# Gathering an eighth of layer 0's source rows in earlier stages, and 128-column products in layer 0

### What does this kernel compute?

```python
# layer 0, per edge (dst = receivers, src = senders)
indicator = heaviside((bins[None, :-1] - d) * (d - bins[None, 1:]), 0.0)   # 32 bins
h = relu(d @ mlp_w1 + mlp_b1)                       # 1 -> 64
mlp = relu(h @ mlp_w2 + mlp_b2)                     # 64 -> 32
iw, mw = normalize_edges(indicator, dst), normalize_edges(mlp, dst)
edge_pds = power(abs(a * nodes[dst] - (1 - a) * nodes[src]), b)
gathered = segment_sum(hstack((iw, mw)) * edge_pds, dst)
out = relu(nodes @ gamma_self_w + gathered @ gamma_gathered_w + gamma_gathered_b)
# layer 2
w = edge_softmax(edge_weight, dst)
for _ in range(3):
    x = segment_sum(w[:, None] * x[src], dst)
```

### What was edited?

In `flat_weights` GpSimd gathers the last unit of each of trips 0 to 19, 80 gathers in all; in `place_windows` it gathers the last unit of trips 20 to 51, 36 gathers ahead of that stage's own 26 and 92 behind them. Each stage then stores its rows to a table in DRAM, and waits for that. `place_steps` moves ahead of both, since the gathers need its source numbers. In layer 0's edges GpSimd gathers 7 of the 8 units of a trip, and SyncE loads the eighth from the table. PE's MLP product and its product with the receivers' rows are each 128 columns wide, the further columns being zeros, and VectorE and ScalarE read the first 64 or 32 columns of each group of 128.

```diff
@@ -36,6 +36,7 @@
 L0_SLOTS = 8
+EARLY_FIRST = 20
 PAD_NODE = NPAD - 1
@@ -189,6 +190,30 @@
+def early_rows(nc, m, ctx, tag, lo, hi):
+
+    rows = ctx.enter_context(nc.sbuf_tensor(tag + "early_rows", [P, hi - lo, UNIT * D], fp32))
+    idx = ctx.enter_context(nc.sbuf_tensor(tag + "early_idx", [P, hi - lo, UNIT], i32))
+    return rows, idx
+
+
+def early_idx(nc, m, idx, lo, hi):
+    steps = m.srcS[:, 0:STEPS].rearrange("p (t s) -> p t s", s=ITER)
+    return nc.scalar.copy(idx[:, :, :], steps[:, lo:hi, ITER - UNIT:])
+
+
+def gather_early(nc, m, rows, idx, trips, sem):
+    for t in trips:
+        for k in range(UNIT):
+            nc.gpsimd.indirect_dma_start(rows[:, t, k * D:(k + 1) * D], None, m.x,
+                                         bass.IndirectOffsetOnAxis(ap=idx[:, t, k:k + 1], axis=0)).then_inc(sem, 16)
+
+
+def store_early(nc, m, sp, rows, lo, hi, s_rows, s_out):
+    sp.wait_ge(s_rows, 16 * UNIT * (hi - lo))
+    sp.dma_start(m.d_early[lo * P:hi * P, :].rearrange("(t p) w -> p t w", p=P), rows[:, :, :]).then_inc(s_out, 16)
+
+
 def flat_weights(nc, m):
@@ -206,6 +231,8 @@
                                        "carry_column", "exp_argument", "exp", "table", "table_out"))
+        early, idx = early_rows(nc, m, ctx, "fw_", 0, EARLY_FIRST)
+        s_idx, s_early, s_early_out = (m.sem("fw_" + n) for n in ("early_idx", "early_rows", "early_out"))
         run = lambda off: m.dst_flat[off:off + STEPS * P].rearrange("(p s) -> p s", p=P)
@@ -262,8 +289,15 @@
+        @block.gpsimd
+        def _(pool):
+            pool.wait_ge(s_idx, 1)
+            nc.gpsimd.nop(nofuse=True)
+            gather_early(nc, m, early, idx, range(EARLY_FIRST), s_early)
+
         @block.scalar
         def _(act):
+            early_idx(nc, m, idx, 0, EARLY_FIRST).then_inc(s_idx, 1)
             act.wait_ge(s_arg, 1)
@@ -289,7 +323,9 @@
                          table[:, :, :, :].rearrange("p i f e -> p (i f e)")).then_inc(s_out, 16)
+            store_early(nc, m, sp, early, 0, EARLY_FIRST, s_early, s_early_out)
             sp.wait_ge(s_out, 16)
+            sp.wait_ge(s_early_out, 16)
@@ -333,6 +369,8 @@
                                        "fields_copied", "tables_out"))
+        early, idx = early_rows(nc, m, ctx, "pw_", EARLY_FIRST, TRIPS)
+        s_idx, s_early, s_early_out = (m.sem("pw_" + n) for n in ("early_idx", "early_rows", "early_out"))
         edges_in = [m.sem(f"pw_edges_in{a}") for a in range(WCHUNKS // 2)]
@@ -446,6 +484,7 @@
         def _(act):
+            early_idx(nc, m, idx, EARLY_FIRST, TRIPS).then_inc(s_idx, 1)
             for j in range(WCHUNKS):
@@ -453,11 +492,17 @@
         def _(pool):
+            FIRST = 9
+            pool.wait_ge(s_idx, 1)
+            nc.gpsimd.nop(nofuse=True)
+            gather_early(nc, m, early, idx, range(FIRST), s_early)
             pool.wait_ge(s_tile, 1)
+            nc.gpsimd.nop(nofuse=True)
             for j in range(WCHUNKS):
...
                                              ).then_inc(edges_in[j // 2], 16)
+            gather_early(nc, m, early, idx, range(FIRST, TRIPS - EARLY_FIRST), s_early)
@@ -485,7 +530,9 @@
             sp.dma_start(m.d_acttab.rearrange("(r u) -> r u", r=WROWS), whole(act_tab)).then_inc(s_q, 16)
+            store_early(nc, m, sp, early, EARLY_FIRST, TRIPS, s_early, s_early_out)
             sp.wait_ge(s_q, 16 * 5)
+            sp.wait_ge(s_early_out, 16)
@@ -931,10 +978,10 @@
-def gather_rows(nc, m, pool, idx, g, cols, table, s_staged, gathered):
+def gather_rows(nc, m, pool, idx, g, cols, table, s_staged, gathered, units=UNITS):
     with nc.gpsimd.Fori(0, TRIPS) as trip:
-        for q in range(UNITS):
+        for q in range(units):
             pool.wait_ge(s_staged, done(trip * UNITS + q))
@@ -1088,8 +1135,9 @@
                 nc.vector.scalar_tensor_tensor(
-                    diff[:, unit.parity, :], g[:, unit.slot, :, :].rearrange("p k w -> p (k w)"),
-                    m.na[:, 0:1], m.ps[unit.parity][2][:, 0:UNIT * D], ALU.mult, ALU.add).then_inc(s_diff, 1)
+                    diff[:, unit.parity, :].rearrange("p (k d) -> p k d", d=D), g[:, unit.slot, :, :],
+                    m.na[:, 0:1], m.ps[unit.parity][2][:, :].rearrange("p (k w) -> p k w", w=P)[:, :, 0:D],
+                    ALU.mult, ALU.add).then_inc(s_diff, 1)
@@ -1147,7 +1195,7 @@
                 for k in range(UNIT):
-                    last = nc.tensor.matmul(m.ps[unit.parity][1][:, k * BINS:(k + 1) * BINS],
+                    last = nc.tensor.matmul(m.ps[unit.parity][1][:, k * P:(k + 1) * P],
                                             hid[:, unit.parity, k * P:(k + 1) * P], m.w2b[:, :],
@@ -1157,9 +1205,9 @@
                 for k in range(UNIT):
-                    last = nc.tensor.matmul(m.ps[unit.parity][2][:, k * D:(k + 1) * D],
+                    last = nc.tensor.matmul(m.ps[unit.parity][2][:, k * P:(k + 1) * P],
                                             ohT[:, unit.parity, k * P:(k + 1) * P],
-                                            m.xb[:, bass.ds(offsets[k], D)], start=True, stop=True)
+                                            m.xb[:, bass.ds(offsets[k], P)], start=True, stop=True)
                 last.then_inc(s_hd, 1)
@@ -1202,7 +1250,7 @@
                     val[:, unit.slot % L0_SLOTS, :, BINS:D],
-                    m.ps[unit.parity][1][:, 0:UNIT * BINS].rearrange("p (k w) -> p k w", w=BINS),
+                    m.ps[unit.parity][1][:, :].rearrange("p (k w) -> p k w", w=P)[:, :, 0:BINS],
                     ACT.Relu).then_inc(s_mlp, 1)
@@ -1236,18 +1284,25 @@
         def _(pool):
-            gather_rows(nc, m, pool, idx, g, D, m.x, s_staged, gathered)
+            gather_rows(nc, m, pool, idx, g, D, m.x, s_staged, gathered, UNITS - 1)
...
         def _(sp):
+            def distances(trip, j):
+                n = trip * UNITS + j
+                sp.wait_ge(s_hc, done(n, 4))
+                sp.dma_start(dist[:, j % 4, :],
+                             m.d_ew[:, bass.ds(n * UNIT * P, UNIT * P)].to_broadcast([D, UNIT * P])
+                             ).then_inc(came[j % 4], 16)
+
             with nc.sync.Fori(0, TRIPS) as trip:
                 for j in range(UNITS):
-                    n = trip * UNITS + j
-
-                    sp.wait_ge(s_hc, done(n, 4))
-                    sp.dma_start(dist[:, j % 4, :],
-                                 m.d_ew[:, bass.ds(n * UNIT * P, UNIT * P)].to_broadcast([D, UNIT * P])
-                                 ).then_inc(came[j % 4], 16)
+                    distances(trip, j)
+                    if j == UNITS - 1:
+                        sp.wait_ge(s_staged, done(trip * UNITS + j))
+                        for k in range(UNIT):
+                            sp.dma_start(g[:, j, k, :], m.d_early[bass.ds(trip * P, P), k * D:(k + 1) * D]
+                                         ).then_inc(gathered[j], 16)
@@ -1354,8 +1409,8 @@
             sp.dma_start(m.b1[:, :], m.L0_gnn_mlp_b1.rearrange("(d o) -> d o", o=1)).then_inc(s_in, 16)
-            sp.dma_start(m.w2b[0:D, :], m.L0_gnn_mlp_w2).then_inc(s_in, 16)
-            sp.dma_start(m.w2b[D:D + 1, :], m.L0_gnn_mlp_b2.rearrange("(o d) -> o d", o=1)).then_inc(s_in, 16)
+            sp.dma_start(m.w2b[0:D, 0:BINS], m.L0_gnn_mlp_w2).then_inc(s_in, 16)
+            sp.dma_start(m.w2b[D:D + 1, 0:BINS], m.L0_gnn_mlp_b2.rearrange("(o d) -> o d", o=1)).then_inc(s_in, 16)
             sp.dma_start(raw[:, 0:1], m.L0_gnn_pd_a.partition_broadcast(P)).then_inc(s_in, 16)
@@ -1368,6 +1423,8 @@
+            nc.vector.memset(m.w2b[:, BINS:], 0.0)
+            nc.vector.memset(node_view(m.xb)[:, :, D:], 0.0)
             nc.vector.memset(m.binS[:, STEPS:], 0.0)
@@ -2202,6 +2259,7 @@
         m.slot_row = sb("slot_row", [1, STEPS], i32)
+        m.d_early = dr("d_early", (TRIPS * P, UNIT * D))
         m.d_extra = dr("d_extra", (STEPS,))
@@ -2227,7 +2285,7 @@
         m.b1 = sb("b1", [D, 1], fp32)
-        m.w2b = sb("w2b", [D + 1, BINS], fp32)
+        m.w2b = sb("w2b", [D + 1, P], fp32)
         m.gw = sb("gw", [P, D], fp32)
@@ -2240,10 +2298,11 @@
         load_edges(nc, m)
+        place_steps(nc, m)
+        m.sem.clear()
         flat_weights(nc, m)
...
         m.sem.clear()
-        place_steps(nc, m)
         m.acc_wide = sb("acc", [P, (BLOCKS + UNIT - 1) * P], fp32)
```

### Where does the old version spend its time?

How to read it: one execution, slowest core, us unless ns; L and a number is a source line. 1 busy time by engine, 2 the same in 40 slices (tenths; PEclk the granted TensorE clock), 3 DMA queues, 4 the chain that set the end, 5 groups by cost and what they waited for, 6 DMA issues and landing times. The chain is left out here.

```text
span 9729.1 us, 237356 instructions
## 1 busy us (share of the span) xinstructions
PE 8057.4 (83%) x57804; PEld 7452.2 (77%) x57909; DVE 6714.5 (69%) x21650; ACT 2805.8 (29%) x9022; POOL 5351.9 (55%) x5451
## 2 busy tenths in 40 slices
PE   0499898888757777777748879999996999999998
PEld 0388888888646666666647769999995999999997
DVE  6677777777778989888969943333333777777776
ACT  0255555555423333333312210000001333333332
POOL 0377777777547777777746610000001777777775
PEclk9777777777679999999979989999997999999999
DMA  2211111111157777777744447777772555555554
GB/s 92 95 49 49 49 49 49 49 49 49 35 167 243 243 244 246 242 243 245 243 140 118 118 176 294 291 293 295 294 294 80 127 127 124 125 125 125 124 125 95
DMA packets 1223981, 1512.74 MB, mean 155 GB/s; under 512 B 625943, under 2 KB 840905, under 8 KB 1223019
## 3 DMA queue, kind: packets, MB, share of 16 engines
q1 hardware_dynamic: 974941, 1157.17, 36.1%
q0 software_dynamic: 189072, 284.89, 12.8%
q10 hardware_dynamic: 59904, 69.89, 2.1%
HBM read 1080.92 MB, written 430.32 MB: 155 GB/s over the span
## 5 line engine op out<-in xcount | busy, mean ns | idle before, releaser
L941 POOL DMA_INDIRECT l3rows<-table,l3idx x1664 | 1603.9, 964 | 2411.2 <-ACT l3columns L924 1851.4
L941 POOL DMA_INDIRECT l0rows<-x,l0idx x1664 | 1719.0, 1033 | 577.5 <-issue 507.0
L1690 POOL DMA_INDIRECT node_rows<-table,l1idx x1664 | 1616.6, 971 | 716.7 <-issue 509.2
L1626 PE MATMUL psum<-l1place_rows,l1lane_rows 128*128 128x196 f32 x6656 | 1509.7, 374 | 0.0
L1536 DVE TENSOR_SCALAR l1lane_rows<-iota,l1columns 128x128 f32<-128x128 f32 x3328 | 1189.0, 357 | 187.7 <-PE psum L1626 184.5
L1626 PEld LDWEIGHTS psum<-l1place_rows,l1lane_rows 128*128 128x128 f32 x6656 | 1149.3, 205 | 99.7 <-issue 25.2
L1537 DVE TENSOR_SCALAR l1place_rows<-l1codes,l1columns 128x196 f32<-128x196 f32 x3328 | 1087.8, 327 | 0.0
L1671 ACT COPY acc<-psum 128x392 f32 x1664 | 717.8, 491 | 1096.2 <-PE psum L1626 985.8
L897 DVE TENSOR_TENSOR acc<-acc,psum 128x128 f32 (+1 forms) x3328 | 843.9, 254 | 226.9 <-PE psum L2061 5.2
L1169 PE MATMUL psum<-l0values,l0onehot 128*128 128x128 f32 x3328 | 707.4, 380 | 186.8 <-DVE l0values L1111 186.5
L1624 PE MATMUL psum<-l1zeros 128*128 128x1 bf16 x1664 | 289.0, 174 | 605.5 <-DVE l1place_rows L1537 317.9
(11 more groups left out here) (388 smaller groups left out, 16454.3 us busy)
## 6 DMA issues: line engine op xcount, KB each, us to landing
dr_adj<-d_adj SPq DMA_DIRECT2D x147, 3136.0 KB
d_adj<-acc SPq DMA_DIRECT2D x832, 392.0 KB
d_rows<-node_rows ACTq DMA_DIRECT2D x416, 164.0 KB
l1s_rows<-d_rows SPq DMA_DIRECT2D x416, 164.0 KB
l0dist<-d_ew SPq DMA_DIRECT2D x416, 128.0 KB
l1dst_all<-d_dst SPq DMA_DIRECT2D x104, 512.0 KB
l3dst_all<-d_dst SPq DMA_DIRECT2D x416, 128.0 KB
l3pre<-ea SPq DMA_DIRECT2D x1664, 32.0 KB
```

Of the source, the lines that this page charges most:

```text
L941: nc.gpsimd.indirect_dma_start(g[:, q, k, 0:cols], None, table, bass.IndirectOffsetOnAxis(ap=idx[:, q, k:k + 1], axis=0)).then_inc(gathere ...
L1626: last = nc.tensor.matmul(m.psum[:, bass.ds(up_to(at[2 + k], 5 * 512 + WCOLS), WCOLS)], lane[:, e, k, :], spot[:, e, k, :], start=False, s ...
L1690: nc.gpsimd.indirect_dma_start(rows[:, q, k, 0:D + 2], None, m.table1, bass.IndirectOffsetOnAxis(ap=idx[:, h, at:at + 1], axis=0)).then_in ...
```

### What were the times without the change?

| | |
|---|---|
| time, median of 3 | 9681.78 us (9681.64 to 9688.48) |
| the profiled execution's own time | 9730.94 us |
| its span | 9729.1 us |
| mean granted TensorE clock | 0.892 |
| first DMA of the weights stage | 53.80 us |
| its table's store is issued | 145.53 us |
| first DMA of the window stage | 153.19 us |
| first DMA of the placing of steps | 268.12 us |
| layer 0's gathers, first and last start | 386.1 and 2611.0 us |
| GpSimd, layer 0's gathers (1664) | 1719.0 us busy, 577.5 us idle before them |

### Did it help?

New time over old: 0.9897, so faster.

The changed kernel takes 9584.87 us (median of 4, 9577.19 to 9588.51) against 9685.13 us before: a ratio of 0.9897, with a 95% interval of 0.9883 to 0.9912, or 100 us less.

A forecast was written before the change was run, and what follows sets the result against it. GpSimd's gathers were taken to bound layer 0's edges. In us: -277 for removed gathers, +17 weights stage, +117 window stage, +3 clearing columns, sum -140, giving 9542 us, range 9490 to 9640 us.

The forecast's parts named there:

- half of the saving would be given back: Whole kernel: half of the saved gather time is given back, the preparing stages being too short for 208 gathers.
- That GpSimd sets the pace: Layer 0's edges: GpSimd sets the pace with 376 gathers in 500 us; VectorE waits 466 us for gathered rows.
- A saving of 277 us, 208 gathers of 1.33 us: Layer 0: one gather in eight removed, 277 us less if nothing else becomes the limit; 1.16 us a step.
- The weights stage would grow by some 17 us: Weights stage, about 100 us: 80 early gathers take 100 us, then a store; some 17 us more.
- The window stage would grow by 115 to 120 us: Window stage: 36 gathers fit early, 118 more at 1.25 us take 148 us, then a store; 115 to 120 us more.
- the store of the early rows: Window stage's end: a store of 4.3 MB, about 20 us.
- Clearing the unused columns: Added work of clearing the unused columns: some 3 us.
- The clock would rise and give PE room: Layer 0, PE: with denser, wider products the granted clock rises from 0.73 and PE has room at 1.16 us a step.
- the time at 9935 us without it: Layer 0, clock stays near 0.73: PE needs about 1.40 us a step, kernel near 9935 us; chance of slower 0.10.

### Why was the prediction right, and where it was off?

The forecast was a gain of 140 us, to 9542 us; 100 us were measured, to 9585 us, within the range of 9490 to 9640 us. Of the 40 us that were missed, 27 are the weights stage, which grew more than forecast, and 15 or a little more are a saving in layer 0 that was put too high; the window stage came out 2 us better.

**The main cause.** GpSimd's gathers set the pace of layer 0, and the change takes 208 of its 1664 away. That gain is partly given back, since the same gathers are made again in earlier stages, and most of their time lengthens those stages. With the early gathers made but not used, the kernel took 9855.66 us against 9693.41 us before: 162 us paid. With them used, and the products left narrow, it took 9598.02 us: 258 us regained. The difference, 95 us (ratio 0.9902), is the result of the whole change (0.9897) within the intervals. The prediction said that half of the saving would be given back; it was some six tenths, 162 of 258 us.

**That GpSimd sets the pace: right.** GpSimd was without a pause over layer 0's gathers before (1719.0 us busy and 507.0 us of issue in 2224.9 us) and still was after (1451.0 and 438.9 in 1893.4 us). VectorE's wait for gathered rows fell from 466 to 142 us. Between the two kernels that differ in the use of the early rows alone, the layer's gathers went from 2184.6 to 1922.8 us, where 7/8 of 2184.6 is 1911.5. With the wide products alone, the granted clock rose to 1.00 and PE's busy time fell, and nothing was gained.

**A saving of 277 us, 208 gathers of 1.33 us: mis-sized by 15 to 19 us.** Timed, it was 258 us with narrow products, and 9855.66 - 9593.6 = 262 us with the whole change. The 1.33 us came from one execution that lay 46 us above its kernel's median; a gather of layer 0 took 1.314 us in the kernel that makes the early gathers and doesn't use them. Once they were used, it took 1.32 us in two traces and 1.30 in one.

**The weights stage would grow by some 17 us: this step failed, and was the largest miss.** It grew by 43.9 us. The step priced its 80 gathers at 1.25 us each, which is their cost with VectorE idle or doing a one-tensor count. There they ran beside scans and other operations of VectorE on two SBUF tensors or at its fast rate (1664 elements in 1.03 us instead of 1.89), and took 130.6 us instead of 100; held back until VectorE was through, they took 99.5 us and none was over 0.95 us. So the slow gathers cost 31 us, and the rest of the stage's growth came out 4 us below the forecast. In the trace, the long gathers are those that ran into such operations, and those beside a count, a reduction or a reciprocal took 0.94 us. A gather reads its row numbers from a tile in SBUF. The Trainium skill (SBUF — State Buffer, "Who interferes with whom") says that a VectorE instruction with two SBUF inputs contends with a GpSimd instruction that reads SBUF, that one in a two-port mode contends too, and that the accumulating form and the reduction do not. By that rule, with the fast rate taken for the two-port mode, the trace agrees in each kind: 3.99 us beside a scan of two tensors, 1.33 us beside a one-tensor operation at the fast rate, 0.94 us beside a count or a reduction. The Trainium skill (SBUF — State Buffer, "A bandwidth-pool intuition that's wrong") has a DMA that GpSimd issues blocked until about 115 ns after VectorE's operation. The trace agrees for one that ended 0.12 us behind an operation of 1.03 us, while one that had begun inside a scan ended 0.75 us behind it.

**The window stage would grow by 115 to 120 us: right,** with 115.1 us. Of its 154 gathers the first 36 hid behind VectorE's work, and the 118 others took 1.25 us each. The forecast had 20 us for the store of the early rows, from no row; from the last gather's end to the next stage were 18.4 us, 14.7 of them behind the store's issue. Clearing the unused columns was put at 3 us and took 2.8.

**The clock would rise and give PE room: it did, but was not needed.** It rose from 0.73 to 1.00, and PE had room. The prediction let the whole gain hang on that rise, and put the time at 9935 us without it. (That figure has PE at 1.40 us a step; its own terms, 444.50 / 376 = 1.18 us and 80 ns for each of two products, make 1.34, and the same addition then gives some 9835 us.) With the early gathers and the narrow products the clock rose as well, to 0.81, PE was 92% busy, and the kernel took the same time (9598.02 us against 9593.6, a difference inside the intervals). The wide products alone brought the clock to 1.00 and the kernel to 1.0015 of its time. So no gain of the wide products is shown. What they would have cost at a clock of 0.73 was not seen, as no run had them at that clock.

### What carries over to other kernels?

Work that is moved off the engine which sets a stage's pace is paid for where it lands: before crediting a saving, take the free time of that engine in the receiving stage and charge all that overhangs (128 gathers, 160 us of GpSimd's time, made one stage 115 us longer here). Price a GpSimd-issued gather by what VectorE runs beside it, not by its median: the same gather took 0.94 us or up to 4.67 us. Take a cost from several executions where it is multiplied by hundreds: one slow trace made 1.33 us of 1.31 here. A higher granted clock on an engine that isn't the limit shows in the profile, and not in the time.

### What was not expected of the hardware?

Making two of layer 0's products wider made PE less busy: 368 of 500 us, instead of 448 in the kernel with the narrow products and the same eight gathered units, since the granted clock went from 0.74 to 1.00. The clock also rose, to 0.81, when the same narrow products merely came more often (1.15 us a step instead of 1.31). A scan of 1664 elements on VectorE (3.6 us) held up a gather that takes 0.94 us undisturbed, and VectorE itself was hardly slowed: its table's store was issued 92.3 us after the stage's first transfer, against 91.7 us before the change and also with the gathers held back.
